# Recommender tower (CIN and MLP): the second stage and the top layers over pairs of tiles

**Profile.** The page is one execution under the profiler, slowest core; times in us unless marked ns, Lnnn a source line. Parts: engine busy times, 40 slices in busy tenths (PEclk is TensorE's granted clock), DMA queues, the critical chain, the costliest instruction groups (busy, mean ns, idle before and its releaser), DMA issues.

```text
span 293.7 us, 6564 instructions
## 1 busy us (share of the span) xinstructions
PE 265.4 (90%) x2546; PEld 241.3 (82%) x2546; DVE 157.6 (54%) x603; ACT 161.8 (55%) x497; POOL 192.6 (66%) x168
## 2 busy tenths in 40 slices
PE   0993999749846999999999999999999999989997
PEld 0441576649856999999999999999999999989996
DVE  7009976995999966904570547064707641671000
ACT  3452434195602876486738666764867386647613
POOL 5778712787888777877787778787877777700000
PEclk9998999968959999999999999999999999999999
DMA  7997763994010000100100020002001100200010
GB/s 250 242 298 191 176 183 69 327 421 153 9 30 9 15 11 16 33 17 14 25 21 15 12 37 10 16 15 35 13 13 25 26 15 13 37 3 2 0 26 1
DMA packets 20304, 20.73 MB, mean 71 GB/s; under 512 B 3768, under 2 KB 18724, under 8 KB 19505
## 3 DMA queue, kind: packets, MB, share of 16 engines
q1 hardware_dynamic: 14407, 11.48, 14.0%
q0 software_dynamic: 5696, 7.22, 9.4%
q10 hardware_dynamic: 170, 1.61, 1.9%
HBM read 15.08 MB, written 5.22 MB: 69 GB/s over the span
## 4 chain that ended last, share of the span: by engine, by line
PE 71%; DMA 11%; ACT 7%; DVE 7%; SPq 2%; issue 2%; DVEq 0%; ACTq 0%
PE tps L763 35%; PE zps L782 16%; DMA w<-in_top1d 5%; PE tps L711 5%; PE tps L814 3%; DVE V L533 3%; ACT mov L581 3%; PE zps L725 3%; PE tps L735 3%; ACT late L625 3%; DMA udram<-scratch 2%; PE mps L725 2%; DMA w<-in_w 2%; PE zps L832 1%; SPq L321 1%
## 5 line engine op out<-in xcount | busy, mean ns | idle before, releaser
L352 POOL DMA_INDIRECT rows<-in_tbl,idx x160 | 187.8, 1174 | 51.1 <-issue 48.5
L763 PE MATMUL tps<-mov,prod 128*127 128x112 f32 (+1 forms) x1024 | 119.3, 278 | 4.9 <-ACT mov L581 4.1
L763 PEld LDWEIGHTS tps<-mov,prod 128*127 128x127 f32 (+1 forms) x1024 | 116.7, 194 | 8.1 <-issue 5.9
L601 ACT COPY T<-tps 127x272 f32<-127x272 f32 (+1 forms) x128 | 46.2, 366 | 37.4 <-PE tps L763 31.8
L782 PE MATMUL zps<-T,V 127*128 127x128 f32 (+1 forms) x464 | 56.9, 282 | 7.2 <-DVE V L535 4.5
L782 PEld LDWEIGHTS zps<-T,V 127*128 127x128 f32 (+1 forms) x464 | 55.2, 198 | 7.5 <-issue 7.5
L446 DVE STREAM_TRANSPOSE emb<-rows 128x416 f32<-128x416 f32 (+2 forms) x24 | 13.7, 584 | 81.5 <-DMA rows<-in_tbl,idx 81.5
L581 ACT COPY mov<-emb 32x208 f32<-32x208 f32 x128 | 47.6, 372 | 14.7 <-DVE emb L446 13.2
L474 DVE TENSOR_TENSOR prod<-emb 128x32 f32<-128x32 f32 (+4 forms) x320 | 43.0, 205 | 0.0
L466 DVE TENSOR_TENSOR prod<-emb 128x640 f32<-128x640 f32 (+4 forms) x80 | 38.6, 519 | 0.0
L711 PE MATMUL tps<-w,w1f 128*128 128x512 f32 (+3 forms) x48 | 20.4, 587 | 11.7 <-DMA w<-in_w 6.9
(11 more groups left out here) (52 smaller groups left out, 150.0 us busy)
## 6 DMA issues: line engine op xcount, KB each, us to landing
udram<-scratch SPq DMA_DIRECT2D x22, 169.0 KB
rows<-in_tbl,idx POOLq DMA_INDIRECT x160, 2.4
w<-in_w SPq DMA_DIRECT2D x2, 832.0 KB, 6.0
late<-pids_dram ACTq DMA_DIRECT2D x1, 1536.0 KB, 11.0
late<-in_top SPq DMA_DIRECT2D x1, 1028.0 KB, 10.1
small<-in_small SPq DMA_DIRECT2D x1, 793.5 KB, 14.0
T<-in_tbl SPq DMA_DIRECT2D x6, 125.0 KB
cross<-T SPq DMA_DIRECT2D x8, 84.5 KB
```

The costliest lines, as they stand in the source:

```text
L352: nc.gpsimd.indirect_dma_start(out=rows[par][:, f * K:(f + 1) * K], out_offset=None, in_=tables[f], in_offset=bass.IndirectOffsetOnAxis(ap ...
L601: last = nc.scalar.copy(dst[:, :, :, u0:u0 + EVAC], src)
L763: last = nc.tensor.matmul(tps[bk][0:RN[c], v * w:(v + 1) * w], prod[h][:, u, R0[c]:R0[c] + RN[c]], mov[h][:, u, :, :], start=True, stop=True)
```

**Old kernel.**

| what | value |
|---|---|
| time, median of 3 runs | 295.68 us (293.19 to 296.27) |
| profiled execution: time, span | 295.52 us, 293.7 us |
| TensorE matmul busy | 265.4 us (90%) |
| ScalarE busy | 161.8 us (55%) |
| VectorE busy | 157.6 us (54%) |
| GpSimd busy | 192.6 us (66%) |
| granted TensorE clock, mean | 0.971 |
| idle of TensorE before the matmuls of `make_t`, before those of `make_z` | 4.9 us, 7.2 us |

**Reference program.**

```python
def _cin_layer(x_prev, x0, W, b):
    return jnp.einsum('bik,bjk,hij->bhk', x_prev, x0, W) + b[None, :, None]
# e: 26 embeddings of width 32 for each of 1024 samples, gathered by ids
x1 = _cin_layer(e, e, W1, b1)
x2 = _cin_layer(x1, e, W2, b2)
z = jnp.sum(jnp.concatenate([x1, x2], axis=1), axis=-1)      # 1024 x 256
h = jnp.concatenate([z, dense_ctx], axis=1)                  # 1024 x 272
h = jnp.maximum(h @ W_top1 + b_top1, 0.0)                    # 512
h = jnp.maximum(h @ W_top2 + b_top2, 0.0)                    # 256
y = h @ W_top3
```

**Modification.** Tiles are put into five units: 0, 1-2, 3-4, 5-6 and 7. `make_t` still runs tile by tile, but `make_z`, `mlp` and `top3` run once a unit, with 256 columns in the three pairs, so the two `make_t` of a pair follow each other. T, TP, `across` and the DRAM buffer have one copy of 256 columns instead of two of 128; h1 and h2 lie in `scratch`. `fill_mov` copies all 26 fields in one copy for each of four partition groups (before: two copies of 13 fields), and waits for all turns of the tile ahead of the first. In a pair, ScalarE fills half 0 of the second tile between the evictions of the first (at k = 8, 10, 12, 14) and half 1 between those of the second (k = 0, 2, 4, 6). For a tile that begins a unit, it fills half 0 ahead of `take_z` and half 1 ahead of `take_h2` of the unit before. `mlp`, `top3`, `take_h1`, `take_h2` and `take_y` change in the same way as `make_z` and `take_z`; the code of VectorE and GpSimd keeps its order.

```diff
+UNITS = ((0,), (1, 2), (3, 4), (5, 6), (7,))
+PB = 2 * P
...
-        tmem = [sb(f"T{n}", [P, TPAIR * P]) for n in range(2)]
-        T = [m[:].rearrange("r (c b) -> r c b", b=P) for m in tmem]
-        TP = [sb(f"TP{n}", [P, len(PAIRED), P]) for n in range(2)]
+        tmem = sb("T", [P, TPAIR * PB])
+        T = tmem[:].rearrange("r (c b) -> r c b", b=PB)
+        TP = sb("TP", [P, len(PAIRED), PB])
...
-        across = [sb(f"across{n}", [P, P]) for n in range(2)]
+        across = sb("across", [P, PB])
...
-        z = late[:, n_top:n_top + 2 * P].rearrange("p (s b) -> p s b", b=P)
-        h1 = late[:, n_top + 2 * P:n_top + 2 * P + N1].rearrange("p (s b) -> p s b", b=P)
-        h2 = late[:, n_top + 2 * P + N1:n_top + 2 * P + N1 + N2].rearrange("p (s b) -> p s b", b=P)
+        z = late[:, n_top:n_top + 2 * PB].rearrange("p (s b) -> p s b", b=PB)
+        h1 = scratch[:, 0:2 * N1].rearrange("p (s b) -> p s b", b=PB)
+        h2 = scratch[:, 2 * N1:2 * N1 + 2 * N2].rearrange("p (s b) -> p s b", b=PB)
...
-            for n in range(TILES):
-
-                par = n % 2
+            for i, unit in enumerate(UNITS):
+
                 for bk in range(4):
-                    sp.wait_ge(tps_free[bk], 4 * n + 5)
-                if n >= 2:
-                    sp.wait_ge(z_full, 2 * (n - 2) + 1)
-                first = TJ[0] + HALF - J0[0]
-                sp.dma_start(cross[par].rearrange("(q p) b -> p q b", p=HALF),
-                             T[par][0:HALF, first:first + HALF, :]).then_inc(cross_written, 16)
-                sp.wait_ge(cross_written, 16 * n + 16)
-                for (q0, q1), to in zip(XQ, (across[par], T[par][:, TONE[1], :])):
-                    sp.dma_start(to[0:(q1 - q0) * HALF, :], cross[par][q0 * HALF:q1 * HALF, :]
-                                 ).then_inc(across_ready[par], 16)
+                    sp.wait_ge(tps_free[bk], 4 * unit[-1] + 5)
+                if i:
+                    sp.wait_ge(z_full, 2 * i)
+                first, w = TJ[0] + HALF - J0[0], len(unit) * P
+                sp.dma_start(cross[:, 0:w].rearrange("(q p) b -> p q b", p=HALF),
+                             T[0:HALF, first:first + HALF, 0:w]).then_inc(cross_written, 16)
+                sp.wait_ge(cross_written, 16 * i + 16)
+                for (q0, q1), to in zip(XQ, (across, T[:, TONE[1], :])):
+                    sp.dma_start(to[0:(q1 - q0) * HALF, 0:w], cross[q0 * HALF:q1 * HALF, 0:w]
+                                 ).then_inc(across_ready, 16)
...
-            def fill_mov(n, h, first):
-
-                if first:
-
+            def fill_mov(n, h, g):
+
+                if g == 0:
                     act.wait_ge(turned[0], n + 1)
-
+                    act.wait_ge(turned[-1], n + 1)
                     act.wait_ge(half_used[h], n + 1)
-                else:
-
-                    act.wait_ge(turned[-1], n + 1)
-                f0, f1 = (0, HALF) if first else (HALF, F)
                 u = (2 * n + h) * U_HALF
-                for g in range(FOUR):
-                    last = nc.scalar.copy(mov[h][g * K:(g + 1) * K, :, g, 1 + f0:1 + f1],
-                                          emb[g * K:(g + 1) * K, u:u + U_HALF, f0:f1])
-                if not first:
+                last = nc.scalar.copy(mov[h][g * K:(g + 1) * K, :, g, 1:1 + F], emb[g * K:(g + 1) * K, u:u + U_HALF, :])
+                if g == FOUR - 1:
                     last.then_inc(mov_ready[h], 1)
 
-            def take_t(n, before=None):
-
-                par = n % 2
+            def take_t(n, before=None, fill_last=False, fill_next=False):
+
+                at = [n in unit and unit.index(n) for unit in UNITS if n in unit][0] * P
                 for k in range(16):
                     c, u0, bk = k % 2, k // 2 * EVAC, k % 4
 
...
                         act.wait_ge(tps_full[bk], 4 * n + (k // 4 + 1))
                     src = tps[bk][0:RN[c], 0:EVAC * FOUR * MCOLS].rearrange("r (u g c) -> r c g u", g=FOUR, c=MCOLS)
                     src = src[:, C0[c]:C0[c] + CN[c], :, :]
-                    dst = T[par][0:RN[c], T0[c]:T0[c] + CN[c], :].rearrange("r c (g u) -> r c g u", g=FOUR)
+                    dst = T[0:RN[c], T0[c]:T0[c] + CN[c], at:at + P].rearrange("r c (g u) -> r c g u", g=FOUR)
                     last = nc.scalar.copy(dst[:, :, :, u0:u0 + EVAC], src)
                     if c == 1:
 
                         for to, f in zip((0, LOW), PAIRED[0]):
                             src = tps[bk][LOW:RN[1], 0:EVAC * FOUR * MCOLS].rearrange(
                                 "r (u g c) -> r c g u", g=FOUR, c=MCOLS)[:, 1 + f:2 * len(PAIRED) + f:2, :, :]
-                            dst = TP[par][to:to + RN[1] - LOW, :, :].rearrange("r c (g u) -> r c g u", g=FOUR)
+                            dst = TP[to:to + RN[1] - LOW, :, at:at + P].rearrange("r c (g u) -> r c g u", g=FOUR)
                             last = nc.scalar.copy(dst[:, :, :, u0:u0 + EVAC], src)
                     last.then_inc(tps_free[bk], 1)
                     if before is not None and k == TOP3_AT:
                         take_y(before)
-
-            def take_z(n):
+                    if fill_last and k % 2 == 0 and k < 2 * FOUR:
+                        fill_mov(n, 1, k // 2)
+                    if fill_next and k % 2 == 0 and k >= 2 * FOUR:
+                        fill_mov(n + 1, 0, k // 2 - FOUR)
+
+            def take_z(i, w):
 
                 for s in range(2):
-                    act.wait_ge(z_full, 2 * n + (s + 1))
-                    nc.scalar.activation(z[:, s, :], zps[s][:, 0:P], ACT.Identity,
+                    act.wait_ge(z_full, 2 * i + (s + 1))
+                    nc.scalar.activation(z[:, s, 0:w], zps[s][:, 0:w], ACT.Identity,
                                          bias=cin_bk[:, s:s + 1]).then_inc(z_ready, 1)
 
...
-                fill_mov(0, h, True)
-                fill_mov(0, h, False)
-
-            for n in range(TILES - 1):
-                take_t(n, n - 1 if n else None)
-                for h in range(2):
-                    fill_mov(n + 1, h, True)
-                take_z(n)
-                take_h1(n)
-                fill_mov(n + 1, 0, False)
-                take_h2(n)
-                fill_mov(n + 1, 1, False)
-            take_t(TILES - 1, TILES - 2)
-            take_z(TILES - 1)
-            take_h1(TILES - 1)
-            take_h2(TILES - 1)
-            take_y(TILES - 1)
-            act.wait_ge(h_ready, 7 * TILES)
+                for g in range(FOUR):
+                    fill_mov(0, h, g)
+
+            for i, unit in enumerate(UNITS):
+                w, after = len(unit) * P, unit[-1] + 1
+                for n in unit:
+                    take_t(n, i - 1 if i and n == unit[0] else None, fill_last=n != unit[0], fill_next=n != unit[-1])
+                if after < TILES:
+                    for g in range(FOUR):
+                        fill_mov(after, 0, g)
+                take_z(i, w)
+                take_h1(i, w)
+                if after < TILES:
+                    for g in range(FOUR):
+                        fill_mov(after, 1, g)
+                take_h2(i, w)
+            take_y(len(UNITS) - 1)
+            act.wait_ge(h_ready, 7 * len(UNITS))
...
-            def make_z(n):
-                par = n % 2
+            def make_z(i, w):
+                n = UNITS[i][-1]
                 for c in range(2):
 
                     for bk in (c, c + 2):
...
                     pe.wait_ge(v_ready, c + 1)
                     for n2, (j, col) in enumerate(Z2[c]):
                         if c == 1 and n2 == Z1_AT:
-                            make_z1(n)
+                            make_z1(i, w)
                         v = (V0[c] + j) * H
-                        moving = T[par][0:RN[c], col, :] if col < TPAIR else TP[par][0:RN[c], col - TPAIR, :]
-                        last = nc.tensor.matmul(zps[1][:, 0:P], V[0:RN[c], v:v + H], moving,
+                        moving = T[0:RN[c], col, 0:w] if col < TPAIR else TP[0:RN[c], col - TPAIR, 0:w]
+                        last = nc.tensor.matmul(zps[1][:, 0:w], V[0:RN[c], v:v + H], moving,
                                                 start=(c == 0 and n2 == 0), stop=(c == 1 and n2 == len(Z2[1]) - 1))
                 last.then_inc(z_full, 1)
 
-            def make_z1(n):
-
-                par = n % 2
-                if n:
-
-                    pe.wait_ge(h_ready, 7 * n)
-                nc.tensor.matmul(zps[0][:, 0:P], small["z1a"][0:RN[0], 0:H], T[par][0:RN[0], TONE[0], :],
+            def make_z1(i, w):
+
+                if i:
+
+                    pe.wait_ge(h_ready, 7 * i)
+                nc.tensor.matmul(zps[0][:, 0:w], small["z1a"][0:RN[0], 0:H], T[0:RN[0], TONE[0], 0:w],
                                  start=True, stop=False)
-                pe.wait_ge(across_ready[par], (n // 2 + 1) * (16 * len(XQ)))
+                pe.wait_ge(across_ready, (i + 1) * (16 * len(XQ)))
                 m = XQ[0][1] * HALF
```

(105 more changed lines are left out.)

**After the run.** The kernel now needs 3.8% more time.

| | before | changed |
|---|---|---|
| time, median | 295.41 us (293.19 to 296.27, 4 runs) | 306.86 us (306.67 to 312.35, 4 runs) |
| ratio, 95% interval | | 1.0384 (1.0338 to 1.0429) |
| profiled execution: time, span | 295.52 us, 293.7 us | 306.92 us, 304.9 us |
| TensorE busy, ScalarE busy | 265.4 us, 161.8 us | 269.7 us, 144.8 us |

A forecast was written before the change was run, and what follows sets the result against it. TensorE was taken to bound the kernel past the prologue, at 26.9 us a tile. Terms: 295.7 - 4 - 2 + 4.2 + 12.7 + 1.5 = 308.1 us; predicted 307.5 us, 8 times in 10 between 299 and 313.

The forecast's parts named there:

- TensorE bounds the kernel before, at 26.9 us a tile: Past the prologue TensorE is busy nearly all of a tile's 26.9 us; only matmul time or small waits can be won.
- 256 columns save 1.3 us a pair, and earlier fills 0.31 us a tile; 6 us in all: On TensorE, 106 wider records a pair save 4 us over three pairs; filling mov early removes gaps, about 2 us.
- A wait inside each pair, 4.2 us a pair: ScalarE stands at k = 8, TensorE runs dry near k = 13; half 0 filled at 19.1 us: 12.7 for three pairs.
- VectorE's order makes the last turn late, and the gathers add little: Inside a pair, the next tile's last turn follows products waiting for half_used[0], until 13.5 us; tile 2's gathers end about then.
- The slow clock, perhaps 1.5 us: On TensorE, idle stretches of 4 us were followed by a granted clock of 0.50, costing perhaps 1.5 us more.
- The wait ahead of tile 0's top layers, 4.2 us: ScalarE fills tile 1's half 0 before tile 0's z eviction, moving it from 96.95 to about 101.3: 4.2 us lost.
- The route by which the change would have won: Evictions and fills catch up using four PSUM banks, 256 columns save all 4 us: 292 us; faster by over 1%, 0.07.

**Why the prediction was right, and where its steps were not.**

The forecast was 307.5 us (299 to 313), slower by over 1% with a chance of 0.85. Measured were 306.86 us, 1.0384 (1.0338 to 1.0429) times the time of the kernel before. The main cause: in a pair the second tile's `make_t` starts some 12 us earlier than before, and its embeddings are not turned by then, since VectorE has its last turn behind products that wait for the first tile; TensorE stops for ScalarE's fills, which wait for that turn. With the gathers and turns of tiles 2 to 7 left out (these tiles then work on the embeddings of tiles 0 and 1), and all else as changed, the kernel took 294.45 us, 12.4 less, and a pair 52.2 to 52.7 us in place of 56.5 to 58.9: fills between the evictions cost nothing once the data are there. With units of one tile and all else as changed it took 298.62 us. Step by step:

- **TensorE bounds the kernel before, at 26.9 us a tile.** Held. The kernel before without those gathers took 294.99 us, ratio 0.9993 (0.9950 to 1.0036), and kept its 26.94 us.
- **256 columns save 1.3 us a pair, and earlier fills 0.31 us a tile; 6 us in all.** The gain was sized too high, and by its own figures it would have been higher: 106 records at 0.230 less 0.214 us are 1.7 us a pair, not 1.3. Two records of 128 columns cost 0.224 us by their starts, not 0.23, and one of 256 costs 0.216 against the 0.214 forecast, so 106 records save 0.8 us a pair. `make_z` and the top layers of two tiles, with the gaps, went from 24.0 us to 22.5: 1.5 us a pair, 4.6 in all.
- **A wait inside each pair, 4.2 us a pair.** The forecast had the second tile's last turn 13.5 us into the pair behind VectorE's products, ScalarE standing at the eviction k = 8 of the first tile's sixteen until then, and TensorE behind ScalarE. Right in mechanism and size for two of the three pairs. The two `make_t` took 34.1 us in pairs 3-4 and 5-6 where they took 29.9 before: 4.2 and 4.3 us. In pair 3-4 the last turn of tile 4 ended 13.6 us into the pair (13.5 forecast), ScalarE had stood 4.04 us at k = 8, TensorE stood at k = 13 and tile 4 started at about 19.4 us (19.1 forecast).
- **VectorE's order makes the last turn late, and the gathers add little.** Held, in pair 1-2 too: there the last turn waited 0.84 us for a gather and ended 14.1 us into the pair. In pairs 3-4 and 5-6 the last gathers of tiles 4 and 6 were issued 7.3 and 7.9 us before the last turns, and gathers land 2.4 us after their issue. What the forecast did not have is the next limit. With all turns ahead of the products the last turns of tiles 2, 4 and 6 waited for gathers until 19.6, 12.5 and 15.0 us into the pair, and the kernel took 309.6 and 311.7 us; the same order of turns cost the kernel before 11.5 us, so these times hold more than the pairs' loss. The gathers bring a tile every 28.2 us in the kernel before, slower than TensorE takes one (26.9); they live on a lead, and a pair wants 12 us of it at once.
- **The slow clock, perhaps 1.5 us.** About its size, and in one pair only. In pair 1-2 the two `make_t` took 36.4 us, 6.5 over before: the 4.2 us of the other pairs, a last turn 0.5 us later, and 64 records that took 9.17 us instead of 7.32 at the lower clock, 1.9 us. From 120 to 126 us the granted clock was 0.50, the lower of its two levels, 1.2 GHz, behind a stop of 3.09 us that ended at 118.4. Behind a stop of 2.17 us in pair 3-4 it fell to 0.50 as well, behind 2.29 us in pair 5-6 it stayed at 1.00. In pair 3-4 the fall cost nothing, since TensorE would have waited for ScalarE's fills in that time: both pairs lost the same. The Trainium skill (TensorE: Matmul & The Clock Gate, "What's actually happening") says the array's clock is gated down by default and activity releases it; the trace agrees, with 0.50 behind idle stretches and 1.00 where TensorE stays busy.
- **The wait ahead of tile 0's top layers, 4.2 us.** The forecast had ScalarE fill tile 1's first half, which needs tile 1's last turn, ahead of tile 0's z eviction, and the eviction moved from 96.95 to 101.3 us, which would be 4.35. In the profiled execution it cost 1.4 us (tile 1 at 102.92 after 101.53). V was ready 2.75 us earlier there, and so was the last turn, while 24 records of `make_z` took 5.46 us instead of 2.92 at a granted clock of 0.50: z came no earlier, the fill did, and the two overlapped. Why V came earlier is not shown. With units of one tile the last turn came at 99.2 us as before, TensorE stood 4.21 us, as forecast, and with the slow clock behind it (granted 0.71 from 100 to 104 us) tile 1 started 5.5 us later than before, at 107.05.

The sum of the profiled execution: +1.4 at tile 0, +15.0 in the two `make_t` of three pairs, -4.6 in `make_z` and the top layers, and -0.6 for the rest: 11.2 us, the difference of the spans (304.9 and 293.7). The forecast had +4.2, +14.2 with the clock, and -6: 12.4 us. That the total came so near is in part luck: the wait at tile 0 came out 2.8 us short in that execution, and 0.8 us more in the pairs and 1.4 us less won made up for most of it. The loss in the pairs, the largest term, was forecast for the right reason.

The route by which the change would have won (evictions and fills catching up, each wait about 1 us) is what the kernel does once the data are there: 294.45 us, not the 292 named. Even then no gain is clear of the noise: the ratio to the kernel before is 0.9973 (0.9931 to 1.0014). In its profiled execution, at 292.08 us the fastest of ten, the three pairs took 4.1 us less than before and tile 1 started 1.0 us later. What took the rest in the other runs is not shown; the wait at tile 0, 5.5 us with units of one tile, could do it.

**What to carry to other kernels.**

Before stages of two tiles are joined, ask when the second tile's first stage will now start, and whether each engine that feeds it has that lead: a pace that keeps up as long as tiles come one by one says nothing about a tile that is wanted 12 us early. Look past the first limit found, as another may stand behind it; only taking the whole supply away showed what the pairs were worth. And a copy for the next tile, put between evictions that TensorE waits for, hands that tile's lateness on to TensorE (stops of 2.2 to 3.1 us here), though putting it behind the evictions gained nothing in the median.

**What the runs showed of the hardware.**

A gather on GpSimd takes 0.94 us and 0.30 to the next, but longer in places while VectorE runs its products. GpSimd in the kernel before with all turns first; VectorE's tensor-tensor products run from 207.4 to 218.3:

```profile
206.15 0.94 POOL L352 DMA_INDIRECT rows<-in_tbl,idx  x1 [0.30 <-issue]
...
209.90 1.88 POOL L352 DMA_INDIRECT rows<-in_tbl,idx  x1 [0.30 <-issue]
212.08 0.99 POOL L352 DMA_INDIRECT rows<-in_tbl,idx  x1 [0.30 <-issue]
213.37 2.08 POOL L352 DMA_INDIRECT rows<-in_tbl,idx  x1 [0.30 <-issue]
215.75 3.42 POOL L352 DMA_INDIRECT rows<-in_tbl,idx  x1 [0.30 <-issue]
219.47 0.95 POOL L352 DMA_INDIRECT rows<-in_tbl,idx  x1 [0.31 <-issue]
```

The long ones of these rows all start in that stretch, and the row behind it is short again. The Trainium skill (GPSIMD Engine Reference, "8. Key points") says that GpSimd shares its SBUF interfaces with VectorE, with contention from instructions of two SBUF inputs, as these products are; the rows fit it, but no run here took the products away from beside the gathers, so the cause is not shown. It bears on this case, since the 20 gathers of a tile at 1.25 us each would be 25 us, and a tile came every 28.2.
